# A relation layer's weighted one-hot on VectorE: eight 128-column instructions per batch, or two of 1024 columns

## The chip, the cores and the metric

The kernel runs on one core of one Trainium2 chip. The time is device time in microseconds of one execution of the whole program, all four layers; a figure for a kernel is the median of its runs. The engines of the core work side by side, each through its own instruction list: TensorE (PE for its matmuls, PEld for its weight loads), VectorE (DVE), ScalarE (ACT), GpSimd (POOL) and SyncE (SP). They wait for one another by semaphores.

## The reference, cut to what matters

Four graph layers follow each other over 6250 nodes of 256 features and 100000 edges sorted by destination. Each normalizes x, forms a message per edge and adds the messages at the destination nodes. The change lies in the second layer, where every edge has one of 16 relations and a weight (`norm` is `edge_weight1`):

```python
all_msg = jnp.einsum('nf,rfo->rno', h, weight)
msg = all_msg[rel_type, src] * norm
all_gate = jnp.einsum('nf,rf->rn', h, gate_weight[..., 0])
gate = jax.nn.sigmoid(all_gate[rel_type, src])[:, None]
msg = msg * gate
agg = jax.ops.segment_sum(msg, dst, num_segments=n_nodes)
return jax.nn.relu(agg)
```

## The kernel before, in words

The edges are cut into steps of 128 that each belong to one tile of 128 destination nodes, and eight steps (G = 8) make a batch; there are 104 batches. The first function, prepare, lays the edge fields out in SBUF as `edges`, one edge per partition and six fields per step: among them LOC, the edge's destination row within its tile, IDX1, the row of its message in a table, and W1, its weight. For the second layer, nodes writes the gated messages of all nodes and relations to `msg_table` in HBM, and relation_edges then does the sum over edges. Its tiles carry the prefix `e1_` in the program, and `e_` in the profile, which leaves numbers out.

In relation_edges each engine has its own loop over the batches; the order on an engine is the order in which the code is written, and four batches (U = 4) are unrolled.

- GpSimd (line 801) issues eight gathers a batch, one for each step: 128 rows of 1 KB from `msg_table` into `rows`, by the row numbers in `index`. Before a batch it waits until the numbers are there (`indexed`) and until TensorE is done with the rows of three batches before (`sum_done`).
- VectorE, for batch b, first casts the row numbers of batch b + 2 (look_up, line 814), then makes the weighted one-hot of batch b + 1 (one_hot, lines 819 to 827), then adds the eight results of batch b from PSUM to `agg`, each in two halves (line 845).
- TensorE (line 865) multiplies, step by step, the one-hot `S` (128 edges x 128 destination rows, the edge's weight where the row is its destination) with the gathered rows. It waits for `made`, the one-hot of the batch, for the step's gather, and for the PSUM bank to be added.

The one-hot is made in four steps: a copy of the batch's fields into `stage` (line 819), a wait for that copy, an instruction over 8 x 128 columns that compares LOC with the column number (line 823), a wait for it, and another over 8 x 128 columns that multiplies by W1 (line 826). Before the comparison VectorE also waits until TensorE is done with the one-hot that `S` held.

The first layer's function, scatter_edges, is also read below. There VectorE makes an unweighted one-hot by one instruction of the form of line 823 (line 664), then eight instructions that compare and multiply with a per-partition number each over 128 columns (line 667), then eight more with an accumulator (line 671), while GpSimd issues indirect transfers that add rows to a table in HBM (line 732):

```python
for g in range(G):
    nc.vector.tensor_scalar(M[:, u, g, :], srow[:, u, g, :], stage[:, u, g, SRC:SRC + 1],
                            stage[:, u, g, W0:W0 + 1], ALU.is_equal, ALU.mult)
```

Of the kernel before, what the change touches and what calls it, by code (L numbers as in the profile page):

```python
# [15 lines left out]
ALU = mybir.AluOpType  # L16
# [4 lines left out]
P = 128  # L21
# [8 lines left out]
G = 8  # L30
# [8 lines left out]
LOC, SRC, IDX1, W0, W1, TAIL = range(FIELDS)  # L39
# [14 lines left out]
@contextmanager  # L54
def semaphores(nc, prefix):

    held = []

    def sem(name):
        held.append(nc.alloc_semaphore(name=prefix + name))  # L60
        return held[-1]

    yield sem
    nc.clear_and_free_semaphores(held)
    nc.all_engine_barrier()


def freed(eng, sem, value):

    if not isinstance(value, int) or value > 0:  # L70
        eng.wait_ge(sem, value)
# [6 lines left out]
def span(start, n):  # L78
    return slice(start, start + n) if isinstance(start, int) else bass.ds(start, n)


def batches(eng, body, unroll):

    for u in range(unroll):
        body(0, u)
    with eng.Fori(1, NBAT // unroll - 1) as it:
        for u in range(unroll):
            body(it, u)
    for u in range(unroll):
        body(NBAT // unroll - 1, u)  # L90


def exists(b):
    return not isinstance(b, int) or b < NBAT


def tiles_of(nc, eng, t, b):

    _, values = nc.values_load_multi_w_load_instructions(
        t["tile_row"][0:1, span(b * G, G)], engines=(eng.engine,), min_val=0, max_val=NT - 1,  # L100
        skip_runtime_bounds_check_because="a step's tile counts at most NT - 1 tile ends")
    return values
# [669 lines left out]
def relation_edges(nc, t, ins):  # L772


    name = "e1_"
    ctx = ExitStack()
    with ctx:
        def sb(n, shape, dt=F32):
            return ctx.enter_context(nc.sbuf_tensor(name + n, shape, dt))

        sem = ctx.enter_context(semaphores(nc, name))

        U = 4
        stage = sb("stage", [P, 2, G, FIELDS])
        S = sb("S", [P, 2, G, P])
        index = sb("index", [P, U, G], I32)
        rows = sb("rows", [P, U, G, F])
        p_sum = [ctx.enter_context(nc.psum_tensor(name + f"psum{i}", [P, 2, F], F32)) for i in range(4)]
        gathered = [[sem(f"gathered{u}_{g}") for g in range(G)] for u in range(U)]
        staged, pace, indexed, made, sum_done, zeroed, added = (  # L790
            sem(n) for n in ("staged", "pace", "indexed", "made", "sum_done", "zeroed", "added"))
        with nc.Block() as block:
            @block.gpsimd
            def _(pool):
                def batch(it, u):
                    b = it * U + u
                    pool.wait_ge(indexed, b + 1)
                    freed(pool, sum_done, (b - (U - 1)) * 4)
                    pool.sem_inc(pace, 1)
                    for g in range(G):  # L800
                        nc.gpsimd.indirect_dma_start(rows[:, u, g, :], None, t["msg_table"][:, :],  # L801
                                                     bass.IndirectOffsetOnAxis(ap=index[:, u, g:g + 1], axis=0)).then_inc(gathered[u][g], 16)

                batches(pool, batch, U)

            @block.vector
            def _(dve):
                nc.vector.memset(t["agg"][:, :, :], 0.0).then_inc(zeroed, 1)

                def look_up(it, u):  # L810

                    for g in range(G):
                        freed(dve, gathered[u][g], it * 16)
                    nc.vector.tensor_copy(index[:, u, :], t["edges"][:, span((it * U + u) * G, G), IDX1]).then_inc(indexed, 1)  # L814

                def one_hot(it, u):

                    b = it * U + u
                    nc.vector.tensor_copy(stage[:, u % 2, :, :], t["edges"][:, span(b * G, G), :]).then_inc(staged, 1)
                    dve.wait_ge(staged, b * 2 + 1)  # L820
                    freed(dve, sum_done, (b - 1) * 4)
                    wide = [P, G, P]
                    nc.vector.tensor_tensor(S[:, u % 2, :, :], stage[:, u % 2, :, LOC].unsqueeze(2).to_broadcast(wide),
                                            t["col_no"][:, :].unsqueeze(1).to_broadcast(wide), ALU.is_equal).then_inc(staged, 1)
                    dve.wait_ge(staged, b * 2 + 2)
                    nc.vector.tensor_tensor(S[:, u % 2, :, :], S[:, u % 2, :, :], stage[:, u % 2, :, W1].unsqueeze(2).to_broadcast(wide),
                                            ALU.mult).then_inc(made, 1)

                def batch(it, u):
                    b = it * U + u  # L830
                    tile = tiles_of(nc, dve, t, b)

                    if exists(b + 2):
                        look_up(it + (u + 2) // U, (u + 2) % U)
                    if exists(b + 1):
                        one_hot(it + (u + 1) // U, (u + 1) % U)
                    for g in range(G):
                        if g % 2 == 0:
                            dve.wait_ge(sum_done, b * 4 + (g // 2 + 1))
                        row = t["agg"][:, bass.ds(tile[g], 1), 0:F].rearrange("p a f -> p (a f)")  # L840
                        for k in range(2):
                            cols = slice(k * F // 2, (k + 1) * F // 2)

                            freed(dve, added, (b * G + g) * 2 + (k - 1))
                            nc.vector.tensor_tensor(row[:, cols], row[:, cols], p_sum[g // 2][:, g % 2, cols], ALU.add).then_inc(added, 1)  # L845

                dve.wait_ge(zeroed, 1)
                look_up(0, 0)
                look_up(0, 1)
                one_hot(0, 0)  # L850
                batches(dve, batch, U)
                dve.wait_ge(added, NBAT * G * 2)
                nc.vector.scalar_tensor_tensor(t["x"][:, :, :], t["agg"][:, :, 0:F], 0.0, t["x"][:, :, :], ALU.max, ALU.add).then_inc(zeroed, 1)
                dve.wait_ge(zeroed, 2)

            @block.tensor
            def _(pe):
                def batch(it, u):
                    b = it * U + u
                    pe.wait_ge(made, b + 1)  # L860
                    for g in range(G):
                        if g % 2 == 0:
                            freed(pe, added, ((b - 1) * G + (g + 2)) * 2)
                        pe.wait_ge(gathered[u][g], it * 16 + 16)
                        last = nc.tensor.matmul(p_sum[g // 2][:, g % 2, :], S[:, u % 2, g, :], rows[:, u, g, :], start=True, stop=True)  # L865
                        if g % 2:
                            last.then_inc(sum_done, 1)

                batches(pe, batch, U)
# [634 lines left out]
```

## Time and profile before

| | us |
|---|---|
| median of 3 runs | 6409.21 |
| lowest and highest run | 6404.43 and 6410.28 |
| the profiled execution | 6408.53 |
| its span | 6406.7 |
| VectorE busy | 3954.2 (62%) |
| GpSimd busy | 3775.7 (59%) |
| TensorE busy, matmuls | 4185.7 (65%) |
| DMA engines, mean rate | 120 GB/s |

The busy shares are means over stages that have different limits. The relation stage stands from about 2641 to 3745 us of the span. A row of the page's groups reads: line, engine, operation, what is written and from what, how many, busy time and the mean of one in ns, then the idle time of the engine just before these instructions and what ended it. "issue" stands where the engine waited for nothing that the profile shows.

### The profile page before, as it was taken

Reading aid. Unit: us, or ns where it says so; the run is one execution under the profiler, and the core shown is the slowest. Engines: PE = TensorE matmul, PEld = TensorE weight load, DVE = VectorE, ACT = ScalarE, POOL = GpSimd, SP = SyncE. Lnnn points to the kernel's source line nnn. Section 1 sums busy time; section 2 is a strip of 40 time slices with the busy share of each in tenths; the row PEclk is TensorE's granted clock in tenths of the full one; section 3 lists DMA queues with packets and bytes.
Section 4 is the critical chain, followed back from the end, with each engine's and each line's share of the span. In section 5 each row is a group of like instructions: output and inputs, shape, how many; then the busy total and the mean of one; then the engine's idle time right before and its main releaser. Section 6 shows DMA issues by size and latency. Waiting matters only on the chain. (4 is left out here: it accounts for less than half of the span.)

```text
span 6406.7 us, 88176 instructions
## 1 busy us (share of the span) xinstructions
PE 4185.7 (65%) x13609; PEld 2660.4 (42%) x13610; DVE 3954.2 (62%) x13629; ACT 2033.0 (32%) x5887; POOL 3775.7 (59%) x3386
## 2 busy tenths in 40 slices
PE   1645545545519999789898954666666247777774
PEld 1544444444404444333333333444444125555553
DVE  2444444444452222466666677888888869999998
ACT  0322222222202222000000024555555146767663
POOL 2488888888810000377777724777777027777773
PEclk9877777777759999755555567888887677877777
DMA  5767666766674444333333312444444125555553
GB/s 189 165 103 105 106 102 106 106 102 106 100 203 144 144 144 144 115 101 101 101 101 101 101 56 82 111 112 111 111 111 111 51 87 157 159 157 156 155 158 115
DMA packets 492510, 766.84 MB, mean 120 GB/s; under 512 B 69206, under 2 KB 383980, under 8 KB 492262
## 3 DMA queue, kind: packets, MB, share of 16 engines
q0 software_dynamic: 240736, 445.53, 32.9%
q1 hardware_dynamic: 251606, 319.83, 15.5%
q14 instruction: 155, 1.27, 0.1%
q8 instruction: 13, 0.21, 0.0%
HBM read 505.58 MB, written 265.39 MB: 120 GB/s over the span
## 5 line engine op out<-in xcount | busy, mean ns | idle before, releaser
L964 POOL DMA_INDIRECT a_rows<-head_table,a_index x1664 | 1597.3, 960 | 576.7 <-issue 383.7
L732 POOL DMA_INDIRECT sums<-e_sums,e_index x832 | 1310.4, 1575 | 419.7 <-DMA sums<-e_sums,e_index 173.0
L801 POOL DMA_INDIRECT e_rows<-msg_table,e_index x832 | 830.0, 998 | 1102.9 <-DVE e_index L814 850.8
L1286 PE MATMUL a_psum<-a_rows,a_S 128*128 128x272 f32 (+1 forms) x3328 | 1200.4, 520 | 76.5 <-DVE agg L1183 74.4
L865 PE MATMUL e_psum<-e_rows,e_S 128*128 128x256 f32 x1664 | 972.3, 694 | 140.1 <-DMA e_rows<-msg_table,e_index 101.4
L1286 PEld LDWEIGHTS a_psum<-a_rows,a_S 128*128 128x128 f32 x3328 | 811.6, 259 | 288.8 <-DVE agg L1183 121.0
L694 PE MATMUL e_psm<-e_M,e_S 128*128 128x128 f32 x1664 | 383.9, 424 | 760.6 <-DVE e_unused L671 760.6
L1183 DVE TENSOR_TENSOR agg<-agg,a_psum 128x128 f32 (+2 forms) x3328 | 801.3, 285 | 100.6 <-PE a_psum L1286 68.7
L865 PEld LDWEIGHTS e_psum<-e_rows,e_S 128*128 128x128 f32 x1664 | 409.7, 304 | 702.7 <-DMA e_rows<-msg_table,e_index 347.7
L694 PEld LDWEIGHTS e_psm<-e_M,e_S 128*128 128x128 f32 x1664 | 356.5, 325 | 801.5 <-issue 774.4
L608 PE MATMUL n_pm<-agg,n_hT 128*128 128x512 f32 x1568 | 687.7, 597 | 0.0
L845 DVE TENSOR_TENSOR agg<-agg,e_psum 128x128 f32 x1664 | 381.6, 283 | 296.8 <-PE e_psum L865 292.2
L681 DVE TENSOR_TENSOR e_index<-e_off,e_stage 128x8 int32<-128x8 f32 x104 | 17.9, 172 | 834.4 <-DMA sums<-e_sums,e_index 834.4
L992 ACT ACTIVATE a_S<-col_no,a_stage 128x128 f32<-128x128 f32 x1664 | 508.1, 388 | 0.1
L1162 DVE TENSOR_TENSOR a_rows<-a_rows,a_bank_top 128x2048 f32<-128x2048 f32 x208 | 471.9, 2269 | 0.0
L466 ACT ACT_TABLE_LOAD x3 | 3.8, 1283 | 1385.8 <-DVE n_var L525 1385.8
L608 PEld LDWEIGHTS n_pm<-agg,n_hT 128*128 128x128 f32 x1568 | 295.3, 191 | 353.2 <-issue 353.2
L547 DVE TENSOR_TENSOR n_msg<-n_pm,n_gate 128x512 f32<-128x512 f32 x196 | 135.6, 692 | 493.3 <-PE n_pm L608 493.3
L700 PE MATMUL e_psum<-agg,e_SM 128*128 x1664 | 428.3, 416 | 0.1
L713 ACT COPY e_SM<-e_psm 128x512 f32<-128x512 f32 x208 | 121.9, 586 | 925.6 <-PE e_psm L694 925.6
L1269 PE MATMUL a_bank_join<-ident,a_join_up 1*72 1x1 f32 x208 | 35.4, 170 | 572.2 <-DVE a_join_down L1087 572.2
L700 PEld LDWEIGHTS e_psum<-agg,e_SM 128*128 128x128 f32 x1664 | 353.9, 220 | 52.0 <-issue 0.2
(208 smaller groups left out, 5490.7 us busy)
## 6 DMA issues: line engine op xcount, KB each, us to landing
msg_table<-n_msg SPq DMA_DIRECT2D x49, 2048.0 KB, 7.5
e_srow<-src_step SPq DMA_DIRECT2D x104, 512.0 KB
a_loc_row<-loc_step SPq DMA_DIRECT2D x104, 512.0 KB
a_rows<-head_table,a_index POOLq DMA_INDIRECT x1664
sums<-n_zero SPq DMA_DIRECT2D x4, 6400.0 KB
f_part<-sums SPq DMA_DIRECT2D x28, 896.0 KB
sums<-e_sums,e_index POOLq DMA_INDIRECT x832
e_rows<-msg_table,e_index POOLq DMA_INDIRECT x832, 2.7
```

The lines of the kernel that those rows point to most:

```text
L608: last = nc.tensor.matmul(pm[slot][:, :], hT[:, par, c, :], w[:, c, p * 2 * F:(p + 1) * 2 * F], start=c == 0, stop=c == 1)
L694: last = nc.tensor.matmul(p_sm[half][:, g % 4, :], S[:, u, g, :], M[:, u, g, :], start=True, stop=True)
L700: last = nc.tensor.matmul(p_sum[pair][:, g % 2, :], SM[:, u, g, :], t["agg"][:, bass.ds(tile[g], 1), 0:F].rearrange("p a f -> p (a f)"), s ...
L732: nc.gpsimd.indirect_dma_start(t["sums"][k][:, :], bass.IndirectOffsetOnAxis(ap=index[:, u, g:g + 1], axis=0), sums[:, u, g, :], None, com ...
L801: nc.gpsimd.indirect_dma_start(rows[:, u, g, :], None, t["msg_table"][:, :], bass.IndirectOffsetOnAxis(ap=index[:, u, g:g + 1], axis=0)).t ...
L845: nc.vector.tensor_tensor(row[:, cols], row[:, cols], p_sum[g // 2][:, g % 2, cols], ALU.add).then_inc(added, 1)
L865: last = nc.tensor.matmul(p_sum[g // 2][:, g % 2, :], S[:, u % 2, g, :], rows[:, u, g, :], start=True, stop=True)
L964: nc.gpsimd.indirect_dma_start(rows[:, u, g, 0:F + H], None, t["head_table"][:, :], bass.IndirectOffsetOnAxis(ap=index[:, u, g:g + 1], axi ...
L992: last = nc.scalar.activation(S[:, u, g, :], t["col_no"][:, :], ACT.Abs, bias=stage[:, u, g, LOC:LOC + 1], scale=-1.0)
L1162: nc.vector.tensor_tensor(feats, feats, weight, ALU.mult).then_inc(s["weighed"], 1)
L1183: nc.vector.tensor_tensor(here[:, cols], here[:, cols], p_sum[g % 4][:, cols], ALU.add).then_inc(s["added"], 1)
L1286: nc.tensor.matmul(p_sum[g % 4][:, 0:WL], S[:, u, g, :], rows[:, u, g, 0:WL], start=True, stop=True).then_inc(s["sum_done"], 1)
```

## The change

The second wait, the comparison and the product over 1024 columns go. In their place stand eight instructions, one for each step of the batch, that each compare the column numbers with the step's LOC and multiply by its W1, both read as one number per partition. The last of the eight raises `made`. Because one increment of `staged` goes, the wait for the copy counts one per batch.

```diff
                     nc.vector.tensor_copy(stage[:, u % 2, :, :], t["edges"][:, span(b * G, G), :]).then_inc(staged, 1)
-                    dve.wait_ge(staged, b * 2 + 1)
+                    dve.wait_ge(staged, b + 1)
                     freed(dve, sum_done, (b - 1) * 4)
-                    wide = [P, G, P]
-                    nc.vector.tensor_tensor(S[:, u % 2, :, :], stage[:, u % 2, :, LOC].unsqueeze(2).to_broadcast(wide),
-                                            t["col_no"][:, :].unsqueeze(1).to_broadcast(wide), ALU.is_equal).then_inc(staged, 1)
-                    dve.wait_ge(staged, b * 2 + 2)
-                    nc.vector.tensor_tensor(S[:, u % 2, :, :], S[:, u % 2, :, :], stage[:, u % 2, :, W1].unsqueeze(2).to_broadcast(wide),
-                                            ALU.mult).then_inc(made, 1)
+                    for g in range(G):
+                        last = nc.vector.tensor_scalar(S[:, u % 2, g, :], t["col_no"][:, :], stage[:, u % 2, g, LOC:LOC + 1],
+                                                       stage[:, u % 2, g, W1:W1 + 1], ALU.is_equal, ALU.mult)
+                    last.then_inc(made, 1)
```

On VectorE, where a batch begins (the end of the adds of the batch before, the tile numbers, the index cast, the copy of the fields, the one-hot, the first adds), the list before reads as follows; `staged` stands under the name of an earlier semaphore with its number, prep_split_p:

```order
L845 TENSOR_TENSOR agg<-agg,e_psum 128x128
L99 TENSOR_LOAD tile_row
L814 CAST e_index<-edges 128x8
L819 COPY e_stage<-edges 128x48
L823 TENSOR_TENSOR e_S<-e_stage,col_no 128x1024 [waits e1_sum_done,prep_split_p]
L826 TENSOR_TENSOR e_S<-e_S,e_stage 128x1024 [waits prep_split_p]
L845 ISA [waits e1_added,e1_sum_done]
L845 TENSOR_TENSOR agg<-agg,e_psum 128x128
```

And the changed list at the same place, whose lines after the one-hot are two lower:

```order
L843 TENSOR_TENSOR agg<-agg,e_psum 128x128
L99 TENSOR_LOAD tile_row
L814 CAST e_index<-edges 128x8
L819 COPY e_stage<-edges 128x48
L823 TENSOR_SCALAR e_S<-col_no,e_stage 128x128 [waits e1_sum_done,prep_split_p]
L823 TENSOR_SCALAR e_S<-col_no,e_stage 128x128 x7
L843 ISA [waits e1_added,e1_sum_done]
L843 TENSOR_TENSOR agg<-agg,e_psum 128x128
```

Nothing has moved; two instructions with a wait each are eight, of which the first waits. The lists of the other engines are the same but for line numbers.

## Rows read from the trace of the kernel before

**Rows 1.** The page: the span, and the relation stage's gathers among its groups.
```profile
span 6406.7 us, 88176 instructions
...
L801 POOL DMA_INDIRECT e_rows<-msg_table,e_index x832 | 830.0, 998 | 1102.9 <-DVE e_index L814 850.8
```
**Rows 2.** Line 801 alone: duration min/median/max, first and last start; idle before it.
```profile
L801 POOL DMA_INDIRECT e_rows<-msg_table,e_index x832: 945/949/1943, 2642.6 to 3725.0; - x167
...
  DVE e_index L814: 850.8, 5
  issue: 251.8, 826
```
**Rows 3.** Timeline (start, us, engine, line, what) at the relation stage's ends.
```profile
2642.59 1.42 POOL L801 DMA_INDIRECT e_rows<-msg_table,e_index  x1 [849.55 <-DVE e_index L814]
...
3724.97 0.95 POOL L801 DMA_INDIRECT e_rows<-msg_table,e_index  x1 [0.31 <-issue]
...
3731.44 13.22 DVE L853 SCALAR_TENSOR_TENSOR x<-agg,x 128x12544 f32<-128x12544 f32 x1
```
**Rows 4.** Lines 823 and 826 alone, columns as in Rows 2.
```profile
L823 DVE TENSOR_TENSOR e_S<-e_stage,col_no x104: 1224/1225/1227, 2641.9 to 3710.1; 128x1024 f32<-128x1024 f32 x104
...
L826 DVE TENSOR_TENSOR e_S<-e_S,e_stage x104: 1224/1225/1226, 2643.1 to 3711.3; 128x1024 f32<-128x1024 f32 x104
```
**Rows 5.** Timeline of the relation stage, two batches: the one-hot and the gathers.
```profile
3002.92 1.23 DVE L823 TENSOR_TENSOR e_S<-e_stage,col_no 128x1024 f32<-128x1024 f32 x1
3003.71 1.25 POOL L801 DMA_INDIRECT e_rows<-msg_table,e_index  x1 [0.30 <-issue]
...
3004.18 1.22 DVE L826 TENSOR_TENSOR e_S<-e_S,e_stage 128x1024 f32<-128x1024 f32 x1
...
3024.11 1.23 DVE L823 TENSOR_TENSOR e_S<-e_stage,col_no 128x1024 f32<-128x1024 f32 x1
3024.28 1.88 POOL L801 DMA_INDIRECT e_rows<-msg_table,e_index  x1 [0.30 <-issue]
...
3025.37 1.23 DVE L826 TENSOR_TENSOR e_S<-e_S,e_stage 128x1024 f32<-128x1024 f32 x1
...
3026.46 0.95 POOL L801 DMA_INDIRECT e_rows<-msg_table,e_index  x1 [0.30 <-issue]
```
**Rows 6.** The first layer's lines 732 and 667 alone, columns as in Rows 2.
```profile
L732 POOL DMA_INDIRECT sums<-e_sums,e_index x832: 1543/1543/2084, 229.0 to 1791.5; - x167
...
L667 DVE TENSOR_SCALAR e_M<-e_srow,e_stage x832: 327/340/646, 218.9 to 1754.2; 128x128 f32<-128x128 f32 x167
```
**Rows 7.** Timeline of the first layer: runs of lines 664 and 667, and transfers.
```profile
232.17 2.13 DVE L667 TENSOR_SCALAR e_M<-e_srow,e_stage 128x128 f32<-128x128 f32 x8
232.84 1.59 POOL L732 DMA_INDIRECT sums<-e_sums,e_index  x1 [0.30 <-issue]
...
1014.57 1.23 DVE L664 TENSOR_TENSOR e_S<-e_stage,col_no 128x1024 f32<-128x1024 f32 x1 [0.23 <-DVE e_stage L661]
1015.14 2.07 POOL L732 DMA_INDIRECT sums<-e_sums,e_index  x1 [0.30 <-issue]
1015.71 2.13 DVE L667 TENSOR_SCALAR e_M<-e_srow,e_stage 128x128 f32<-128x128 f32 x8
1017.51 1.54 POOL L732 DMA_INDIRECT sums<-e_sums,e_index  x1 [0.30 <-issue]
...
1752.43 2.13 DVE L667 TENSOR_SCALAR e_M<-e_srow,e_stage 128x128 f32<-128x128 f32 x8
1752.65 1.54 POOL L732 DMA_INDIRECT sums<-e_sums,e_index  x1 [0.30 <-issue]
```
**Rows 8.** Busy us by engine, clock, DMA in one stretch; then weight loads in the timeline.
```profile
core 0: us, PE busy (x) PEld busy (x) DVE busy (x) ACT busy (x) POOL busy (x), PEclk, DMA share, GB/s
2700.00:3700.00 1000.00, 899.37 (x1539) 378.49 (x1538) 615.59 (x1925) 0.00 (x0) 765.45 (x770) 0.52 0.35 101
...
3018.37 0.50 PEld L865 LDWEIGHTS e_psum<-e_rows,e_S 128*128 128x128 f32 x2 [0.79 <-issue]
...
3019.53 0.50 PEld L865 LDWEIGHTS e_psum<-e_rows,e_S 128*128 128x128 f32 x2 [0.66 <-DMA e_rows<-msg_table,e_index]
```

## The prediction

> **What bounds the kernel now.** The change lies in one stage, relation_edges, so I read that stage alone. The page gives the span, 6406.7 us, and shows the stage's largest GpSimd group, the gathers of line 801: 832 of them, 830.0 us busy, 998 ns each in the mean [rows 1]. The reader should see the waits of that line next: between gathers the engine idles 251.8 us over 826 gaps, 0.305 us each, all put down to "issue", that is to nothing that another engine does. The 850.8 us on the index cast of line 814 are the time before the stage begins, with no more than five occurrences [rows 2]. So once the stage runs, GpSimd is never held by a semaphore: it issues a gather, idles 0.305 us, and issues the next.
>
> The timeline then gives the ends: the first gather starts at 2642.59, the last at 3724.97, and the stage's closing vector instruction starts at 3731.44 [rows 3]. That is 1082.4 us for 831 steps, 1.303 us a step, and a tail of 6.5 us. The median gather takes 0.949 us [rows 2], so an undisturbed step is 0.949 + 0.305 = 1.254 us, and 831 of them would be 1042.1 us. The 40.3 us between are gathers that last longer than the median; the busy time says the same, 830.0 - 832 x 0.949 = 40.4 us. This is the quantity that the forecast turns on.
>
> What lengthens them? The timeline of two batches shows it. The gather that starts at 3003.71 lasts 1.25 us and the one at 3024.28 lasts 1.88 us. Each starts while the first 1024-column instruction (line 823) runs, which ends at 3004.15 and 3025.34 [rows 5]. If a gather needs something at 0.13 us after its start that line 823 holds until its end, the first is late by 4.15 - 3.84 = 0.31 us and the second by 25.34 - 24.41 = 0.93 us; measured are 0.30 and 0.93. The second 1024-column instruction (line 826) holds none: the gather slips in between the two and its successor comes 1.25 us or more later, as line 826 ends (line 826 ends at 3026.60, and the gather from 3026.46, at its point at 3026.59, lasts 0.95) [rows 5]. Going through all 104 batches in the timeline, 102 gathers are lengthened by more than 30 ns under line 823, and hardly one elsewhere. So 40.4 / 104 = 0.39 us a batch is spent waiting for line 823.
>
> **The change part by part.** *Removed: the two 1024-column instructions*, 104 x (1.225 + 1.225) us of VectorE [rows 4], 2.49 us a batch from the start of the first to the end of the second [rows 5], and with them the hold of 40.4 us on GpSimd's path.
>
> *Removed: a semaphore increment and a wait between them.* The gap is some 0.03 us and VectorE's; nobody waits for it.
>
> *Added: eight 128-column instructions.* Their twin is in the trace of before, in the first layer: line 667, an equality and a product with two per-partition numbers, 128x128 f32 to 128x128 f32. One lasts 0.340 us (median), from 0.327 to 0.646 [rows 6], and eight in a row take 2.13 us since they overlap [rows 7]. So VectorE's one-hot gets shorter, 2.13 against 2.49 us. That gives nothing by itself: the one-hot is made a batch ahead, VectorE is busy 615.59 us of 1000 there [rows 8], and GpSimd waits for none of it.
>
> *What the eight do to GpSimd* decides the sum, and the first layer answers it, because GpSimd issues indirect transfers there too (line 732: 1.543 us in the minimum and the median, 2.084 at most [rows 6]). There is an instruction of 1024 columns there as well, line 664, of the same form as line 823, and then line 667. The transfer at 1015.14 lasts 2.07 us; line 664 ends at 15.80, and 15.80 - 0.53 - 15.14 gives the same 0.13 us. The next one, at 1017.51, comes to that point at 1017.64, inside line 667's run (to 1017.84), and lasts 1.54 [rows 7]. In 152 cases a transfer comes to that point inside a run of line 667; the first starts at 232.84 and lasts 1.59, the last starts at 1752.65, 0.35 us into the run, and lasts 1.54 [rows 7]. Their mean is 3.5 ns over the median, the worst 0.07 us. The hold goes the other way: single instructions of line 667 last up to 0.646 us, so they wait for GpSimd, at VectorE's cost.
>
> In the relation stage one or two gathers a batch would meet the run (1.7 at most, 2.13 / 1.254). At 3.5 ns that is 104 x 1.7 x 0.0035 = 0.6 us; at the worst seen, 0.07 us, it is 12.4 us. Below nothing it can't be, since the hold is all that a gather loses now. I take 0.6 us, the mean over the same instruction form, and keep 0 to 12.4 for the range.
>
> Line 664 and line 823 hold a transfer, and line 667 doesn't [rows 5, 7]. The Trainium skill says otherwise of the second: "SBUF — State Buffer", section "Who interferes with whom", has a scalar-operand instruction in a two-port mode keep GpSimd off the shared ports for its whole length. A tensor-tensor instruction with both inputs in SBUF takes by that page only the read side, which it infers does not stop descriptor generation. By the page's rule for scalar operands the sum would be that of the second rival below, some 6415; by the rows it is 6369.5.
>
> *Who is late next.* With 1.254 us a gather, TensorE must take a gather's rows in that time. Its granted clock in the stage is mostly the lower level, 1.2 GHz (0.52 of full) [rows 8], and its modelled busy time is 899 us of 1000. But weight loads for successive gathers start 1.16 us apart, at 3018.37 and 3019.53 [rows 8], so it can go below 1.254, and it idles before loads for data of the gather. GpSimd may run three batches ahead of TensorE's sums, which gives it room.
>
> *Sum.* 40.4 - 0.6 = 39.8 us from the span: 6406.7 becomes 6366.9. The profiled execution took 6408.53 us, 1.8 over its span and 0.7 under the median of the runs, 6409.21. So I expect a median of 6369.5.
>
> **The rivals.**
> *The run of eight is one hold.* If the eight leave no gap in which a gather gets in, the first gather that meets the run waits for its end. Read points now come on average 1.225 - 0.39 = 0.84 us after line 823 starts, so the wait would be 2.13 - 0.84 = 1.29 us, 134 us in 104 batches, against 40.4: 94 us more, 6503. It decides from a wait of 0.39 us a batch on. For it: single instructions of line 667 do wait for GpSimd, so the two share something. Against it: 152 transfers that met such a run and lost 3.5 ns.
>
> *Each instruction is a hold of its own.* A gather would then wait up to one step of the run, 2.13 / 8 = 0.27 us, 0.13 in the mean, at the point where it reads and again where it writes: 104 x 1.7 x 2 x 0.13 = 46 us, against 40.4: 6415, and 6397 if it happens at one of the two points only (23 us, plus the spread). The same 152 cases speak against it, though the relation stage's gathers are another transfer (0.949 instead of 1.543 us).
>
> *TensorE takes GpSimd's place.* If it can't keep a step below the present 1.303 us, nothing is gained: 6409. Against it: the 1.16 us above.
>
> **How the numbers follow.** Forecast 0.85; one hold for the run 0.05; a hold for each 0.06; TensorE 0.04. What a measurement can tell here is 0.2%, 12.8 us, so faster means below 6396.4. Faster: 0.85 and a little of the third case, 0.87. Same: the rest of it and TensorE, 0.08. Slower: 0.05. The range: 40.4 us with nothing lost and the 6 us spread of the runs at the low end, 6363; 12.4 us lost and the same spread at the high end, 6386. That holds nearly all of the 0.85.
>
> **What would show it.** In the changed profile the gathers of the relation stage should have a mean near 950 ns instead of 998 and busy time near 790 us, with 0.305 us of idle time before each unchanged; the eight instructions near 0.34 us, some up to 0.6. First to last gather should be near 1042 us. A mean above 990 ns, with gathers lengthened inside the run of eight, makes one of the first two rivals right. Unlengthened gathers with idle time that ends on TensorE make it the third.

## The result, and the profile after

The changed kernel is slower: 6459.03 us, median of 6 runs from 6454.87 to 6463.15, against 6406.29 us, median of 6 runs from 6404.43 to 6410.28. The ratio is 1.0082, with a 95% interval from 1.0069 to 1.0094. Forecast were 6369.5 us and a range from 6363 to 6386.

The stage that was changed did what was forecast. The page of the kernel after gives the span and the gathers, as in [rows 1]; then line 801 alone and line 823 alone (minimum/median/maximum in ns, first and last start), as in [rows 2, 4]:

```profile
span 6457.7 us, 88632 instructions
...
L801 POOL DMA_INDIRECT e_rows<-msg_table,e_index x832 | 790.4, 950 | 1102.4 <-DVE e_index L814 850.5
```
```profile
L801 POOL DMA_INDIRECT e_rows<-msg_table,e_index x832: 942/946/1171, 2641.4 to 3684.0; - x167
...
  DVE e_index L814: 850.5, 5
  issue: 251.3, 825
  PE e_psum L863: 0.6, 2
```
```profile
L823 DVE TENSOR_SCALAR e_S<-col_no,e_stage x832: 327/340/570, 2640.7 to 3671.5; 128x128 f32<-128x128 f32 x167
```

The mean gather fell from 998 to 950 ns, its longest from 1943 to 1171, and the idle time before gathers is what it was. The timeline of the stage's ends answers [rows 3]; in the middle of it, a run of eight lies over a gather and lengthens it from 0.95 to 1.05 us:

```profile
2641.41 1.05 POOL L801 DMA_INDIRECT e_rows<-msg_table,e_index  x1 [849.26 <-DVE e_index L814]
...
3018.43 2.13 DVE L823 TENSOR_SCALAR e_S<-col_no,e_stage 128x128 f32<-128x128 f32 x8
3019.31 1.05 POOL L801 DMA_INDIRECT e_rows<-msg_table,e_index  x1 [0.30 <-issue]
...
3684.03 0.95 POOL L801 DMA_INDIRECT e_rows<-msg_table,e_index  x1 [0.30 <-issue]
...
3690.56 13.23 DVE L851 SCALAR_TENSOR_TENSOR x<-agg,x 128x12544 f32<-128x12544 f32 x1
```

From first to last gather are 1042.6 us, against 1082.4 before. So the time was won here and lost elsewhere. I cut both traces at the first VectorE instruction of each function:

| stage, us | before | after | difference |
|---|---|---|---|
| relation_edges (second layer) | 1115.6 | 1075.9 | -39.7 |
| attention_edges, third layer | 1099.4 | 1090.4 | -9.0 |
| attention_edges, fourth layer | 1136.6 | 1240.5 | +103.9 |
| all others | 3055.1 | 3050.9 | -4.2 |
| span | 6406.7 | 6457.7 | +51.0 |

The fourth layer's attention_edges is not touched by the change. Its line 1157 (1159 before) stands at the head of VectorE's loop over the batches. First that line before, then after, in the fourth layer: its own durations, and the idle time of VectorE ahead of it (us, times) by what ended it:

```profile
L1159 DVE TENSOR_SCALAR a_growth<-a_z x104: 158/180/415, 5262.7 to 6338.6; 1x8 f32<-1x8 f32 x104
...
  ACT a_z L1025: 13.4, 14
```
```profile
L1157 DVE TENSOR_SCALAR a_growth<-a_z x104: 158/160/408, 5209.6 to 6389.6; 1x8 f32<-1x8 f32 x104
...
  issue: 87.7, 23
  ACT a_z L1023: 7.9, 3
```

After the change VectorE stands still 23 times, 3.81 us each, with no semaphore to wait for. The loop makes 24 passes, so that is once a pass, after each jump back. Now the third layer, whose loop is the same function: before, then after.

```profile
L1159 DVE TENSOR_SCALAR a_growth<-a_z x104: 133/159/413, 3937.0 to 4980.9; 1x8 f32<-1x8 f32 x104
...
  issue: 63.0, 23
  ACT a_z L1025: 36.4, 37
```
```profile
L1157 DVE TENSOR_SCALAR a_growth<-a_z x104: 158/293/418, 3893.0 to 4927.7; 1x8 f32<-1x8 f32 x104
...
  ACT a_z L1023: 94.5, 104
```

The sign is turned round: before, it was the third layer's loop that stood still. What VectorE waits for is seen in the table of DMA queues (packets, MB, share of 16 engines), in the row of queue 14, which carries instructions. In this order: before in the third layer and in the fourth, after in the third and in the fourth.

```profile
q14 instruction: 126, 1.03, 0.3%
```
```profile
q14 instruction: 12, 0.10, 0.0%
```
```profile
q14 instruction: 12, 0.10, 0.0%
```
```profile
q14 instruction: 127, 1.04, 0.2%
```

A loop that stands still fetches its instructions again: 127 - 12 = 115 packets, 5 for each of 23 jumps back, 8192 bytes each (1.04 MB / 127). In the timeline of after, one such jump: the last instruction of a pass, 3.83 us of nothing, the first of the next pass; GpSimd is late behind it, since TensorE frees its rows later.

```profile
5905.74 0.41 DVE L1075 TENSOR_TENSOR_SCAN a_top<-a_new_dst,a_bank_turn 72x128 f32<-72x128 f32 x1
...
5909.98 0.16 DVE L1157 TENSOR_SCALAR a_growth<-a_z 1x8 f32<-1x8 f32 x1 [3.83 <-issue]
5910.06 2.27 DVE L1160 TENSOR_TENSOR a_rows<-a_rows,a_bank_top 128x2048 f32<-128x2048 f32 x1
...
5916.30 0.94 POOL L962 DMA_INDIRECT a_rows<-head_table,a_index  x1 [3.87 <-PE a_psum L1284]
```

Why the same stall costs 104 us in one layer and 9 in the other is seen in the busy time by engine (PE, weight loads, DVE, ACT, POOL; clock, DMA share, GB/s): before in the fourth layer, after in the fourth layer, before in the third layer.

```profile
5500.00:5800.00 300.00, 219.97 (x920) 163.13 (x919) 278.72 (x1061) 208.75 (x637) 218.88 (x230) 0.79 0.53 158
```
```profile
5500.00:5800.00 300.00, 207.02 (x837) 154.24 (x836) 254.21 (x970) 188.23 (x572) 199.27 (x209) 0.74 0.49 143
```
```profile
3897.00:4996.00 1099.00, 690.51 (x2496) 479.18 (x2496) 930.07 (x3440) 547.61 (x2081) 801.40 (x832) 0.79 0.39 107
```

In the fourth layer VectorE was busy 278.72 of 300 us: it sets the pace, and what it loses is lost. In the third it was busy 85% with 63 us of stall among the rest, and without the stall it waits 94.5 us for ScalarE at the same place.

### The profile page after: what moved, and what is told of

It reads as the page before. It is cut to its first block and busy times, and to the rows that moved or that the text cites. A ratio compares the mean times of both kernels' runs of the same rounds, so it can differ in the third digit from the quotient of the medians.

```text
span 6457.7 us, 88632 instructions
## 1 busy us (share of the span) xinstructions
PE 4176.0 (65%) x13609; PEld 2674.3 (41%) x13610; DVE 3924.4 (61%) x14253; ACT 2024.5 (31%) x5887; POOL 3724.6 (58%) x3386
## 5 line engine op out<-in xcount | busy, mean ns | idle before, releaser
L732 POOL DMA_INDIRECT sums<-e_sums,e_index x832 | 1309.7, 1574 | 419.9 <-DMA sums<-e_sums,e_index 173.3
L801 POOL DMA_INDIRECT e_rows<-msg_table,e_index x832 | 790.4, 950 | 1102.4 <-DVE e_index L814 850.5
L1284 PE MATMUL a_psum<-a_rows,a_S 128*128 128x272 f32 (+1 forms) x3328 | 1237.4, 534 | 68.5 <-DVE agg L1181 66.9
L863 PE MATMUL e_psum<-e_rows,e_S 128*128 128x256 f32 x1664 | 927.3, 667 | 145.3 <-DMA e_rows<-msg_table,e_index 100.9
L1284 PEld LDWEIGHTS a_psum<-a_rows,a_S 128*128 128x128 f32 x3328 | 840.7, 268 | 286.9 <-DVE agg L1181 104.5
L863 PEld LDWEIGHTS e_psum<-e_rows,e_S 128*128 128x128 f32 x1664 | 392.6, 292 | 680.0 <-DMA e_rows<-msg_table,e_index 321.1
```

The lines of the kernel that those rows point to most:

```text
L732: nc.gpsimd.indirect_dma_start(t["sums"][k][:, :], bass.IndirectOffsetOnAxis(ap=index[:, u, g:g + 1], axis=0), sums[:, u, g, :], None, com ...
L1284: nc.tensor.matmul(p_sum[g % 4][:, 0:WL], S[:, u, g, :], rows[:, u, g, 0:WL], start=True, stop=True).then_inc(s["sum_done"], 1)
```

## The experiments

**Theory.** The change makes VectorE's list longer: the one-hot stands there 12 times (prologue, unrolled loop, the batches after it), so 12 x 6 more instructions, less 7 for waits and register work, 65 in all. Every later loop starts 65 places later, and whether a loop is fetched again on each pass hangs on that place. **Rival.** The eight instructions do something to the later stages that is not their number. The first four runs separate the two: instructions of no use are put between the second and the third layer, on one kernel or the other. All are the same edit with another count, and the memsets (single-element writes of zero) themselves cost nothing to speak of; in the trace of the first, 44 of them start within 0.7 us:

```profile
L528 DVE MEMSET n_spare<- x44: 59/59/59, 3725.9 to 3726.6; 1x1 f32 x44
```

**1. After, shifted on by 44.**

```diff
+        spare = sb("spare", [1, 128])
...
                 nc.vector.scalar_tensor_tensor(var[:, :], var[:, :], 1.0 / F, diff[:, :], ALU.mult, ALU.add).then_inc(var_ready, 1)
+                for k in range(44 if layer == 2 else 0):
+                    nc.vector.memset(spare[:, k:k + 1], 0.0)
```

> The changed kernel with 44 one-element memsets on VectorE ahead of the third layer's loops, which do nothing but move what follows in VectorE's instruction list by 44 places. Code theory: the fourth layer's loop (348 instructions, which now start at place 2444) is fetched anew in each pass because it lies over one block of instructions too many; moved by 44 it lies over one block fewer, so the 3.8 us of idle time at its head go, the fourth layer's edge stage takes about 1137 us instead of 1240, the third's stays near 1090, and the kernel takes about 6357 us (6459 less 104, and some 2 us for the memsets). Rhythm theory: the fourth layer lost because it now begins at another moment or under another pattern of TensorE's clock, and places in the list do not matter: about 6461 us, stage near 1240.

Measured: 6361.71 us against 6418.6 of the kernel before on the same chip, ratio 0.991 (0.9893 to 0.9926). The fourth layer's attention_edges takes 1144.4 us, the third's 1088.0. The line at the head of the loop has lost its idle time in the fourth layer:

```profile
L1160 DVE TENSOR_SCALAR a_growth<-a_z x104: 158/159/409, 5210.2 to 6295.2; 1x8 f32<-1x8 f32 x104
...
  ACT a_z L1026: 10.8, 8
```

Useless instructions give back 98 us of stage time (1240.5 + 1090.4 against 1144.4 + 1088.0). The loss was the place, not the work.

**2. After, shifted on by 64.**

```diff
-                for k in range(44 if layer == 2 else 0):
+                for k in range(64 if layer == 2 else 0):
```

> The same with 64 memsets. Code theory: by the places at which the loops of before and after fitted or not, 64 puts the fourth layer's loop on the good side still and the third layer's loop on the bad side: instruction fetches in every pass of the third layer's edge stage, which goes back to about 1099 us, none in the fourth's (1137), about 6368 us in all. Rhythm theory: 6462 us.

Measured: 6375.39 us against 6418.6, ratio 0.9929 (0.9912 to 0.9945). With 65 + 64 = 129 places the loops stand nearly 128 on from where they stood before the change, and the pattern of before is back: third layer 126 packets and 1099.1 us, fourth 12 packets and 1139.8 us. A period of 128 goes with that.

**3. Before, shifted by 65.** The kernel before, with two 1024-column instructions, and 65 memsets.

```diff
+                for k in range(65 if layer == 2 else 0):
+                    nc.vector.memset(spare[:, k:k + 1], 0.0)
```

> The kernel before, with its two 1024-column instructions, and 65 memsets, which put the loops of the third and fourth layers at just the places that they have in the changed kernel (1455 and 2444). Code theory: the relation stage stays at 1116 us, the third layer's edge stage goes to 1090, the fourth's to 1240, about 6502 us in all: the loss without the change. Rhythm theory: about 6410 us.

Measured: 6501.85 us against 6418.6, ratio 1.013 (1.0113 to 1.0146). The fourth layer takes 1243.0 us with 127 packets. VectorE's idle time ahead of the loop's first line there, and the gathers on the page:

```profile
  issue: 86.6, 23
```
```profile
L804 POOL DMA_INDIRECT e_rows<-msg_table,e_index x832 | 833.1, 1001 | 1102.9 <-DVE e_index L817 851.0
```

The loss comes without the change. The rival falls.

**4. Before, shifted by 108.** The loops stand one place off those of run 1.

```diff
-                for k in range(65 if layer == 2 else 0):
+                for k in range(108 if layer == 2 else 0):
```

> The kernel before with 108 memsets, so that both loops lie within the fewest blocks. Code theory: no fetches in either stage, 1090 and 1137 us, about 6402 us; its distance to the changed kernel moved by 44 is then what the eight instructions do by themselves, about 40 us. Rhythm theory: about 6412 us.

Measured: 6406.78 us against 6418.6, ratio 0.9984 (0.9974 to 0.9994); 11 and 12 packets, 1090.1 and 1141.1 us. Against run 1, with both loops free of the stall in both kernels, the eight instructions alone are worth 6406.78 - 6361.71 = 45.1 us; their gathers are busy 43.8 us less:

```profile
L804 POOL DMA_INDIRECT e_rows<-msg_table,e_index x832 | 833.1, 1001 | 1103.3 <-DVE e_index L817 851.3
```
```profile
L804 POOL DMA_INDIRECT e_rows<-msg_table,e_index x832 | 789.3, 949 | 1103.1 <-DVE e_index L817 851.5
```

**5. After, shifted on by 72.** Eight more than run 2, to see how sharp the edge is.

```diff
-                for k in range(64 if layer == 2 else 0):
+                for k in range(72 if layer == 2 else 0):
```

> The changed kernel with 72 memsets, eight more than the run with 64. Code theory, with the places at which loops have fitted or not so far (a loop must lie in three blocks of 128 instructions, with the first block's start 40 to 47 places after a multiple of 128): both later loops are then one block over, so fetches in every pass of both, 1099 and 1240 us, about 6475 us in all, some 100 us more for eight memsets. Rhythm theory, or a threshold elsewhere: 6375 us as with 64.

Measured: 6477.85 us, one run, against 6413.32. Third layer 126 packets, 1094.5 us; fourth 127 packets, 1251.9 us. Now both loops stand still, as the one row over both layers shows (46 = 2 x 23):

```profile
  issue: 162.9, 46
```

Eight memsets more than in run 2, and 102 us (on another chip, where the kernel before took 5 us less). All starts of the loops, counted in VectorE's list of the built program, go with one rule: a loop is fetched once where it lies in three blocks of 128 instructions, with a block's edge 40 to 43 places after a multiple of 128 (42 in the table).

| kernel | 3rd layer's loop, 324: start | last place in its blocks | packets | 4th layer's loop, 348: start | last place | packets |
|---|---|---|---|---|---|---|
| before | 1390 | 392 | 126 | 2379 | 381 | 12 |
| after | 1455 | 329 | 12 | 2444 | 446 | 127 |
| run 1 (after + 44) | 1499 | 373 | 11 | 2488 | 362 | 12 |
| run 2 (after + 64) | 1519 | 393 | 126 | 2508 | 382 | 12 |
| run 3 (before + 65) | 1455 | 329 | 12 | 2444 | 446 | 127 |
| run 4 (before + 108) | 1498 | 372 | 11 | 2487 | 361 | 12 |
| run 5 (after + 72) | 1527 | 401 | 126 | 2516 | 390 | 127 |

"Last place" is (start - 42) mod 128 + length; up to 384 the loop is fetched once, above that on each pass. The relation stage's own loop adds four cases: in runs 7, 9, 10 and 11 below it has 296, 289, 289 and 321 instructions from places 651, 651, 651 and 652, that is last places of 393, 386, 386 and 419, and it is fetched on each pass (121 or 122 packets). These leave 40 to 43 for the edge; with 44 to 47, which the expectation above still had, runs 9 and 10 would have fitted. That the limit is three blocks, and the period just 128, is an assumption that goes with these places: periods up to 130, or limits from 377 to 414 with other edges, go with them as well. No run shows the memory that holds the instructions.

**6. The first layer in the same manner.** On the changed kernel, without memsets, line 664's comparison over 1024 columns becomes eight with one number per partition. This adds 42 places ahead of the later loops, which puts them at 1497 and 2486.

```diff
-                    nc.vector.tensor_tensor(S[:, u, :, :], stage[:, u, :, LOC].unsqueeze(2).to_broadcast([P, G, P]),
-                                            t["col_no"][:, :].unsqueeze(1).to_broadcast([P, G, P]), ALU.is_equal)
+                    for g in range(G):
+                        nc.vector.tensor_scalar(S[:, u, g, :], t["col_no"][:, :], stage[:, u, g, LOC:LOC + 1], None, ALU.is_equal)
```

> The changed kernel, no memsets, with the same exchange in the first layer: its one-hot (line 664, one instruction of 1024 columns) by eight of 128 columns. That alone adds 42 instructions ahead of the third and fourth layers' loops (they start at 1497 and 2486), where code theory has both fit. Code theory and hold theory together: first layer's transfers back to 1.543 us in the mean (1.575 before), up to 26 us less there; fourth layer's edge stage 1137 us; 6335 to 6360 us. If the places do not matter: 6435 to 6460.

Measured: 6338.8 us (6337.31 to 6341.57) against 6408.53, ratio 0.9892 (0.9875 to 0.9908), the fastest of all kernels here. scatter_edges takes 1567.6 us instead of 1591.4, and its transfers 1546 ns instead of 1574 in after:

```profile
L732 POOL DMA_INDIRECT sums<-e_sums,e_index x832 | 1286.4, 1546 | 421.2 <-ACT e_sums L718 172.5
```

The hold by a two-input instruction over 1024 columns is thus worth something in the first layer too, and both later loops are fetched once (11 and 12 packets).

The remaining runs ask why the run of eight does not hold GpSimd. Each was run once, and what is read is the mean gather, not the whole time. All have memsets (68, 32, 76, 75 and 42) that keep the two later loops where they are fetched once; the cuts below leave these out.

**7. Sixteen two-input instructions.** Each of the two over 1024 columns of before becomes eight over 128, with two inputs; these lines stand in their place.

```diff
+                    thin = [P, P]
+                    for g in range(G):
+                        last = nc.vector.tensor_tensor(S[:, u % 2, g, :], stage[:, u % 2, g, LOC:LOC + 1].to_broadcast(thin), t["col_no"][:, :], ALU.is_equal)
+                    last.then_inc(staged, 1)
+                    dve.wait_ge(staged, b * 2 + 2)
+                    for g in range(G):
+                        last = nc.vector.tensor_tensor(S[:, u % 2, g, :], S[:, u % 2, g, :], stage[:, u % 2, g, W1:W1 + 1].to_broadcast(thin), ALU.mult)
                     last.then_inc(made, 1)
```

> The kernel before with each 1024-column instruction of the relation layer's one-hot cut into eight of 128 columns, still with two tensors in SBUF as inputs; 68 memsets keep the later loops where they fit. Read in the relation stage alone: if the hold on a gather ends with each instruction, whatever its form, gathers are lengthened by 0.13 us at most and their mean falls from 998 to about 955 ns (stage near 1080 us). If the form with two tensors holds a gather as long as such instructions follow each other, the mean stays at 998 ns or rises over 1020 (stage 1115 us or more).

Measured: 6378.08 us against 6408.53; the mean gather is 967 ns, the longest 1288.

```profile
L804 POOL DMA_INDIRECT e_rows<-msg_table,e_index x832 | 804.7, 967 | 1102.9 <-DVE e_index L817 859.3
```

Neither number that was expected came; 967 lies nearer to the one for a hold that ends with each instruction. These start 202 ns apart. The relation stage's own loop, now 296 instructions from place 651, was fetched on each pass (121 packets), and the stage took 1090.5 us. GpSimd waited only 2.7 us for row numbers right behind those 23 stops: where VectorE has time to spare, the stall is small, as in the third layer.

**8. One long copy in addition.** A copy of 1020 columns with one input, whose result nobody reads, behind the eight.

```diff
                     last.then_inc(made, 1)
+                    nc.vector.tensor_copy(extra[:, u % 2, :, :], t["edges"][:, 0:170, :])
```

> The changed kernel with a copy of 128x1020 f32 from SBUF to SBUF behind the eight instructions of every batch, into a tile that nobody reads (32 memsets keep the later loops where they fit). It has one tensor as input, like the eight, but lasts about 0.6 to 1.2 us instead of 0.34. If a one-input instruction holds a gather until it ends, as line 823 did, gathers under the copy are lengthened by up to its duration and the mean rises from 950 to 965 ns or more (over 12 us in the stage); if only instructions with two tensors hold, the mean stays within 5 ns of 950, and the copy itself is lengthened where it meets a gather.

Measured: 6412.7 us against 6408.53; the mean gather is 1009 ns. One gather of the timeline, beside its copy:

```profile
L805 POOL DMA_INDIRECT e_rows<-msg_table,e_index x832 | 839.5, 1009 | 1103.2 <-DVE e_index L818 852.1
```
```profile
3009.57 1.51 POOL L805 DMA_INDIRECT e_rows<-msg_table,e_index  x1 [0.30 <-issue]
3009.58 0.68 DVE L830 COPY e_extra<-edges 128x1020 f32<-128x1020 f32 x1
```

The gather comes to its point, 0.13 us after its start, at 3009.70; the copy ends at 3010.26, and the 0.56 us between are what it is longer. So an instruction with one input holds GpSimd as well, and the form (one input or two) does not tell the eight from line 823.

**9. That copy in eight pieces.** Eight copies of 126 columns.

```diff
+                    for k in range(8):
+                        nc.vector.tensor_copy(extra[:, u % 2, 21 * k:21 * k + 21, :], t["edges"][:, 21 * k:21 * k + 21, :])
```

> As the run with the added copy (one input, 1020 columns, 0.68 us, gathers 1009 ns in the mean), with the copy cut into eight of 126 columns that follow each other without a wait; 76 memsets keep the later loops where they fit. If a one-input instruction holds a gather for its own length and lets it in between two, the gathers' mean falls from 1009 to 960 ns or less. If a run of one-input instructions holds as one, it stays at 1009 or rises, since eight take longer than one.

Measured: 6447.96 us against 6413.32; the mean gather is 1056 ns, more than with one copy.

```profile
L805 POOL DMA_INDIRECT e_rows<-msg_table,e_index x832 | 878.6, 1056 | 1103.0 <-DVE e_index L818 855.4
```
```profile
3004.09 1.87 POOL L805 DMA_INDIRECT e_rows<-msg_table,e_index  x1 [0.30 <-issue]
3004.68 1.16 DVE L831 COPY e_extra<-edges 128x126 f32<-128x126 f32 x8
```

The eight copies start 134 ns apart, and the gather waits for all of them: here a run of eight is one hold, the mechanism of the prediction's first rival. The gather began 0.59 us ahead of the run, long past 0.13 us. The run ends at 3005.84; less the 0.92 us that it cost, that is 3004.92, 0.83 us after the gather's start: a second point at which it can be held. Over all batches, of 76 gathers that have only this second point inside a run of copies, 73 are lengthened, by 0.82 us in the mean. Under line 823 before the change there are 81 such gathers, and they lose 0.003 us in the mean, while all 102 that have the first point under it lose 0.40: the two-input instruction holds the first point alone, the copies both. The stage's own loop was fetched on each pass here too, as in runs 10 and 11, so the time of the stage (1164.2 us) isn't that of the copies alone:

```profile
q14 instruction: 121, 0.99, 0.3%
```

**10. Eight compare-and-multiply instructions with constants.** The operation of line 823, but with constants in place of numbers per partition; its result isn't read either.

```diff
+                    for k in range(8):
+                        nc.vector.tensor_scalar(extra[:, u % 2, 21 * k:21 * k + 21, :], t["edges"][:, 21 * k:21 * k + 21, :], 1.0, 2.0, ALU.is_equal, ALU.mult)
```

> The changed kernel with eight more instructions of its own kind behind the eight (an equality and a product over 126 columns), but with two constants in place of the two per-partition numbers, so that they should start about 134 ns after each other as the eight copies did, and not 256 ns; nobody reads what they write. Gap theory: a gather gets in only where VectorE leaves a gap between two such instructions, so these hold as one and the gathers' mean rises to about 1056 ns, as with the eight copies. Form theory: a compare-and-multiply doesn't hold a gather, whatever its scalars, so the mean stays near 950.

Measured: 6450.36 us against 6417.91; starts 134 ns apart, mean gather 1057 ns.

```profile
L806 POOL DMA_INDIRECT e_rows<-msg_table,e_index x832 | 879.2, 1057 | 1102.1 <-DVE e_index L819 855.1
```

The operation is that of line 823, and the hold is there. What is different is that line 823 has numbers per partition, and its eight start (2.14 - 0.34) / 7 = 0.256 us apart.

**11. The eight copies spaced.** Each waits for the one before it.

```diff
+                    for k in range(8):
+                        nc.vector.tensor_copy(extra[:, u % 2, 21 * k:21 * k + 21, :], t["edges"][:, 21 * k:21 * k + 21, :]).then_inc(copies, 1)
+                        dve.wait_ge(copies, b * 8 + (k + 1))
```

> The eight copies of 126 columns again, but each waits until the one before has finished, so that VectorE leaves a gap between any two (some 210 to 260 ns from start to start in place of 134). Gap theory: gathers get in between, the mean falls from 1056 ns to below 975. If it is a copy as such that holds gathers, or the number of copies, the mean stays at 1056 or rises, as the eight now take longer.

Measured: 6434.74 us against 6417.91; the copies now start 261 ns apart (median), and the mean gather falls from 1056 to 958 ns.

```profile
L806 POOL DMA_INDIRECT e_rows<-msg_table,e_index x832 | 797.0, 958 | 1166.0 <-DVE e_index L819 919.3
```
```profile
3006.62 1.11 POOL L806 DMA_INDIRECT e_rows<-msg_table,e_index  x1 [0.30 <-issue]
3006.69 2.33 DVE L832 COPY e_extra<-edges 128x126 f32<-128x126 f32 x8
```

The same copies, as much work, a run twice as long, and a gather inside it loses 0.16 us and not 0.9. It is the gap between instructions that lets GpSimd in. The stage takes 1150.0 us, 14 us less than in run 9, though its gathers alone take 82 us less. GpSimd now waits 69.4 us for the index cast of line 819 within the stage, and 64.8 us of this stand right behind the 23 stops at which VectorE's loop is fetched again. In run 9 the same stops cost GpSimd 3 us; most likely the waits between copies have taken the time that VectorE had to spare.

## Why the prediction was wrong

**What bounds the stage, and the hold of line 823: right.** 39.8 us were forecast for the stage and 39.7 came, first to last gather 1042 and 1042.6 us. Between two kernels whose later loops stand alike (runs 1 and 4) it is 45.1 us, 43.8 of them in the gathers; line 823 lengthened them by more in run 4 (833.1 us busy) than in the profile from which the forecast was made (830.0).

**The eight instructions: right, a little more than nothing.** The gathers lose 790.4 - 832 x 0.946 = 3.3 us, where 0.6 was taken and 12.4 was the bound. That the stage's gain still came out to 0.1 us is in part luck: the median gather was 3 ns shorter after the change, 2.5 us in all. The twin in the first layer was the right row.

**The two rivals on GpSimd's holds: rightly set low, for a reason that was not known.** The prediction took the first layer's transfers as proof that this form holds nothing. Runs 8 to 10 show that instructions with one input do hold; what saves the eight, as run 11 shows for copies, is that they start 256 ns apart and leave gaps. With starts 134 ns apart the first rival's mechanism is real, 1056 ns a gather. Another explanation would be that instructions with numbers per partition take nothing that GpSimd needs. The trace of after speaks against it: 111 of the 832 instructions of line 823 last over 0.45 us, where the median is 0.34, and 110 of them end 0.97 to 1.01 us after a gather began, so they wait for GpSimd, as the prediction read of line 667. No run has such instructions closer together than 256 ns; that they would then hold as one is argued from the copies. The Trainium skill, "SBUF — State Buffer", section "Who interferes with whom", which the prediction set against the first layer's rows, lets a copy or a scalar instruction in a two-port mode hold GpSimd for its whole length. Run 8 agrees (1.51 us for 0.95), though no row tells an instruction's mode; runs 9 and 10 show the hold for a whole run of eight. The Trainium skill also lets, there, an instruction with two inputs hold only what GpSimd reads; one held point of two under line 823 goes with that. What it infers from it, that such an instruction doesn't stop descriptor generation, line 823 contradicts for these gathers with 1.88 us for 0.95 [rows 5].

**TensorE as the next to be late: right that it is not.** GpSimd waited 0.6 us for it in the whole stage.

**The sum: wrong, and this step alone.** It reads "39.8 us from the span", as if what a stage gains is what the program gains. The term left out is the length of VectorE's list: 65 places, +103.9 us in the fourth layer, -9.0 in the third. With -39.7 in the changed stage and -4.2 elsewhere that is the +51.0 us of the span. It could have been seen. The page of before has the row

```profile
q14 instruction: 155, 1.27, 0.1%
```

and line 1159, in two loops of nearly the same shape, stood still 63.0 us in one and not in the other, with "issue" behind it. I read only the changed stage, and wrote of the lists that "nothing has moved": nothing in order, but all later places had. The chance of slower, 0.05, stood on a hold of GpSimd that never came; the range held only the stage's own unknowns.

**What stays open.** The idle time at the loop's head is 87.7 us of the 103.9. Of the other 16 us, 13.4 are two shorter stops, again by "issue" and 24 times each, ahead of lines 1131 and 1181 of the fourth layer after the change:

```profile
  issue: 9.5, 24
```
```profile
  issue: 3.9, 24
```

The kernel before has no idle time by "issue" at these two places; run 3, whose loop stands at the same place as after the change, has 9.7 and 3.9 us. Why one stop at the loop's head lasts 2.5 us in the mean in one stage (third layer of run 5) and 4.6 in another (fourth layer of run 5) isn't known.

## What to carry to other kernels

Before a stage's gain is put down as the program's, count how many instructions the edit adds to an engine's list ahead of later loops; where two loops of the same code differ by "issue" at their heads and by packets of an instruction queue, their time hangs on where they stand, and such a difference (98 us here for 44 memsets) can hide or feign the edit's own. Compare an edit with both versions padded to the same places. And on an engine that sets the pace, a loop near such an edge deserves a deliberate place, since it can turn with any edit ahead of it.

## What the runs showed of the hardware

- VectorE's loops of 289 to 348 instructions are fetched anew on each pass, five packets of 8192 bytes and 2.5 to 4.6 us in the mean, or not at all, by their place modulo 128 in the list. The Trainium skill, "Runtime: NRT & Kernel Launch", section "Instruction fetch mechanics", says that a taken branch out of the two blocks at hand (16 KiB, 256 instructions each) stalls for a fetch. The trace agrees on the stall, 3.83 us. It differs on the blocks: the packets have 8192 bytes, and loops that start at 2444 and 2516 are fetched anew while those at 2379 and from 2486 to 2508 are not, which no edges 256 apart allow.
- A run of VectorE instructions that start 134 ns apart holds a gather of GpSimd until the run ends (1056 ns in the mean); one whose instructions start 256 to 261 ns apart costs it next to nothing (950 and 958 ns). Eight instructions with numbers per partition over 128 columns are of the second kind by themselves. Eight with two inputs, 202 ns apart, lie between (967 ns).
- A gather has two points at which it can be held, 0.13 and 0.83 us after its start. An instruction with two inputs over 1024 columns held it at the first alone (102 gathers; none of 81 at the second by more than 0.05 us), copies at both (runs 8 and 9). For instructions with constants (run 10) the second point is shown by 70 of 74 gathers, the first by two alone.
